# Rebuilding the first stage of a pre-norm transformer layer on eight cores: normalisation moved to ScalarE, more tiles in flight, norms of unrotated q and k

**Profiler page.** How to read it: one execution, slowest core, us unless ns; L and a number is a source line. 1 busy time by engine, 2 the same in 40 slices (tenths; PEclk the granted TensorE clock), 3 DMA queues, 4 the chain that set the end, 5 groups by cost and what they waited for, 6 DMA issues and landing times. The chain is left out here.

```text
span 2059.1 us, 32751 instructions; the slowest of 8 cores (2042.9 to 2059.1 us)
## 1 busy us (share of the span) xinstructions
PE 1795.8 (87%) x10850; PEld 655.0 (32%) x10850; DVE 890.1 (43%) x1384; ACT 1424.6 (69%) x1466; POOL 266.2 (13%) x193
## 2 busy tenths in 40 slices
PE   1556999999989999999999999898557899999799
PEld 1433223223223323323322322222123334434333
DVE  3453553553344465354345355352237332232533
ACT  1222888888878888888888878999514584674460
POOL 5882000000000000000000000000124000000600
PEclk9877999999999999999999999999879999999999
DMA  6532221221411221222122121142377110110413
GB/s 189 146 101 45 71 63 33 63 55 34 88 45 34 65 65 42 44 60 60 34 62 60 37 55 49 50 96 70 70 241 239 43 42 1 42 42 11 173 42 123
DMA packets 70333, 148.40 MB, mean 72 GB/s; under 512 B 8864, under 2 KB 29728, under 8 KB 69152
## 3 DMA queue, kind: packets, MB, share of 16 engines
q1 hardware_dynamic: 52640, 111.96, 17.1%
q0 software_dynamic: 17536, 34.36, 9.1%
HBM read 121.91 MB, written 33.55 MB: 76 GB/s over the span
## 5 line engine op out<-in xcount | busy, mean ns | idle before, releaser
L714 ACT ACTIVATE pp<-ps_s,biasM 128x1024 bf16<-128x1024 f32 x1024 | 1105.2, 1116 | 166.5 <-PE ps_s L607 150.1
L620 PE MATMUL ps_o<-pp,vb 128*64 128x512 bf16 x1024 | 414.6, 405 | 23.4 <-ACT pp L714 10.5
L604 PE MATMUL ps_s<-qb,kb 64*128 64x512 bf16 x1024 | 395.8, 387 | 31.7 <-ACT pp L714 29.8
L622 PE MATMUL ps_o<-pp,vb 128*64 128x512 bf16 x1024 | 415.5, 406 | 0.0
L607 PE MATMUL ps_s<-qb,kb 64*128 64x512 bf16 x1024 | 398.1, 389 | 0.0
L227 PE MATMUL ps_x<-XT,wqk 128*128 128x512 bf16 x768 | 252.3, 402 | 8.2 <-DVE raw L246 7.9
L628 PE MATMUL ps_d<-pp,mats 128*32 128x512 bf16 x2048 | 206.0, 392 | 0.0
L901 POOL DMA_DIRECT2D qc<-qwT_in x96 | 50.9, 531 | 1196.4 <-DVE tS L761 1196.4
L604 PEld LDWEIGHTS ps_s<-qb,kb 64*128 64x128 bf16 x1024 | 94.7, 93 | 320.6 <-issue 320.5
L620 PEld LDWEIGHTS ps_o<-pp,vb 128*64 128x64 bf16 x1024 | 108.8, 106 | 258.9 <-issue 258.9
L1154 PE MATMUL ps_m<-hT,wl 128*128 128x512 bf16 x768 | 184.6, 384 | 0.0
(11 more groups left out here) (110 smaller groups left out, 1702.3 us busy)
## 6 DMA issues: line engine op xcount, KB each, us to landing
sc<-sT_in SPq DMA_DIRECT2D x96, 256.0 KB
xt<-x_in SPq DMA_DIRECT2D x32, 512.0 KB, 4.1
swb<-raw SPq DMA_DIRECT2D x192, 64.0 KB, 2.1
qc<-qwT_in POOLq DMA_DIRECT2D x96, 128.0 KB, 4.0
w_bf<-wout SPq DMA_DIRECT2D x48, 256.0 KB, 3.6
wl<-w_bf POOLq DMA_DIRECT2D x6, 2048.0 KB, 8.8
yb<-x_in SPq DMA_DIRECT2D x16, 512.0 KB, 4.9
x2scr<-yb SPq DMA_DIRECT2D x16, 512.0 KB, 3.0
```

Of the source, the lines that this page charges most:

```text
L604: t.matmul(ps_s[:, o0:o0 + 512], kb[0:64, k0:k0 + 128], qb_[0:64, q0:q0 + 512], start=True, stop=True, tile_position=(0, 0))
L620: t.matmul(ps_o[0:64, :], vb[:, v0:v0 + 64], pp[:, b0:b0 + 512], start=(kt == 0), stop=(kt == 31), tile_position=(0, 0))
L622: t.matmul(ps_o[64:128, :], vb[:, v0 + 64:v0 + 128], pp[:, b0 + 512:b0 + 1024], start=(kt == 0), stop=(kt == 31), tile_position=(0, 64))
L714: s.activation(pp[:, (j % NPB) * 1024:(j % NPB) * 1024 + 1024], ps_s[:, (j % 2) * 1024:(j % 2) * 1024 + 1024], AF.Exp, bias=biasM[:, p % 2 ...
```

**Old kernel.**

| what | value |
|---|---|
| time, median of 3 runs | 2055.89 us (2054.52 to 2060.77) |
| profiled execution, its own time | 2060.72 us |
| its span, slowest core (core 4) | 2059.1 us (the cores: 2042.9 to 2059.1) |
| busy over the span: PE, ACT, DVE, POOL | 1795.8, 1424.6, 890.1, 266.2 us |
| busy from 0 to 200 us: PE | 90.57 us |
| busy from 0 to 200 us: DVE, ACT, POOL | 87.42, 43.46, 128.75 us |
| first matmul of scores (start of the second stage) | 192.11 us |

**Computes.**

```python
# x: (4, 4096, 1024) float32, 16 heads of 64
xn = layernorm(x)                                   # over the last axis, no gain
q, k, v = xn @ Wq.T + bq, xn @ Wk.T + bk, xn @ Wv.T + bv
q, k = rope(q), rope(k)                             # rotary position embedding
attn = softmax(q @ k.T / 8)                         # per head
x = x + (attn @ v) @ Wo.T + bo
h = layernorm(x)
for blk in range(3):                                # 4-bit weights, dequantised, plus LoRA
    y = gelu(layernorm(qlora_linear(h, 2 * blk)))
    h = qlora_linear(y, 2 * blk + 1) + h
x = x + h
```

**Change tried.** The tiles of x go in pairs (index k) through eight buffers. ScalarE takes over the normalisation as scale and shift; VectorE makes the shift `nb = -mean * rs`. The projections rotate over four PSUM banks, and VectorE evicts those of step k two steps later. GpSimd squares raw q and k (before the rotation) as soon as a group is evicted; a small matmul and a maximum for each group follow within the loop, the last group's on VectorE and behind the loop. The rotation of the fourth group of keys moves into the second stage, where the scores wait for it ahead of their 25th tile of keys. The second set of weights is loaded by GpSimd after its squares.

```diff
-NX = 6
+NX = 8
@@ GpSimd
-                    for g in range(32):
-                        g_.wait_ge(x_rs, g // 4 + 1)
-                        if g >= 4:
-                            g_.wait_ge(x_tp, g - 3)
-                        g_.tensor_scalar(
-                            out=xn[:, (g % 4) * 1024:(g % 4) * 1024 + 1024],
-                            in0=xt[:, (g % NX) * 1024:(g % NX) * 1024 + 1024],
-                            scalar1=mv[:, 2 * g:2 * g + 1], scalar2=rs[:, g:g + 1],
-                            op0=ALU.subtract, op1=ALU.mult).then_inc(x_nrm, 1)
-                        if g == 8:
-                            g_.dma_start(wqk[:, 2048:4096], wqk_in[1]).then_inc(wqk_ld[1], 16)
-                            g_.dma_start(wvb[:, 2048:4096], wv_in[1]).then_inc(wv_ld[1], 16)
+                    for r in range(5):
+                        g_.wait_ge(raw_done, r + 1)
+                        if r >= 2:
+                            g_.wait_ge(nm_done, r - 1)
+                        c0 = (r % 2) * 1024
+                        g_.tensor_tensor(sqb[:, c0:c0 + 1024], raw[:, c0:c0 + 1024],
+                                         raw[:, c0:c0 + 1024], ALU.mult).then_inc(sqg_done, 1)
+                    g_.dma_start(wqk[:, 2048:4096], wqk_in[1]).then_inc(wqk_ld[1], 16)
+                    g_.dma_start(wvb[:, 2048:4096], wv_in[1]).then_inc(wv_ld[1], 16)
                     g_.wait_ge(wqk_ld[1], 16)
                     g_.wait_ge(wv_ld[1], 16)
@@ TensorE: order of projections (V, K, Q) and norms (N) behind the transposes of pair k
+                AFTER = {k: [] for k in range(18)}
+                for tb in range(8):
+                    first, second = 2 * tb + 3, 2 * tb + 4
+                    if tb == 7:
+                        first = second = 17
+                    AFTER[first] += [("K", tb)]
+                    AFTER[first] += [("V", 2 * tb)]
+                    AFTER[second] += [("V", 2 * tb + 1)] + ([("Q", tb)] if tb < 4 else [])
+                for k, r in ((8, 0), (9, 1), (12, 2), (13, 3), (16, 4)):
+                    AFTER[k] += [("N", r)]
+                AFTER[17] = [("K", 7), ("V", 14), ("V", 15), ("N", 5)]
@@
-                                if u >= 2:
-                                    t.wait_ge(aux_free, u - 1)
+                            if u >= 4:
+                                t.wait_ge(aux_free, u - 3)
@@ ScalarE
+                    for k in range(18):
+                        if k < 16:
+                            s.wait_ge(x_mv, k + 1)
+                            s.activation(lnv[:, 2 * k:2 * k + 2], mv[:, 4 * k:4 * k + 4].rearrange(
+                                "p (t k) -> p t k", k=2)[:, :, 1], AF.Ln, bias=cols[:, 96:97])
+                            s.drain()
+                            s.activation(rs[:, 2 * k:2 * k + 2], lnv[:, 2 * k:2 * k + 2],
+                                         AF.Exp, scale=-0.5).then_inc(x_rs, 1)
+                        if 1 <= k < 17:
+                            s.wait_ge(x_nb, k)
+                            for g in (2 * k - 2, 2 * k - 1):
+                                if g >= 4:
+                                    s.wait_ge(x_tp, g - 3)
+                                s.activation(xn[:, (g % 4) * 1024:(g % 4) * 1024 + 1024],
+                                             xt[:, (g % NX) * 1024:(g % NX) * 1024 + 1024],
+                                             AF.Identity, scale=rs[:, g:g + 1],
+                                             bias=nb[:, g:g + 1]).then_inc(x_nrm, 1)
+                        if k >= 2:
+                            for g in (2 * k - 4, 2 * k - 3):
+                                s.wait_ge(x_tp, g + 1)
+                                s.activation(XT3[:, :, g * 128:(g + 1) * 128],
+                                             tbank(g).rearrange("p (c t) -> p c t", c=NCH),
+                                             AF.Identity).then_inc(x_t, 1)
@@ VectorE
+                    for k in range(16):
+                        stats(k)
+                        if k >= 1:
+                            shift(k - 1)
...
+                        if k == 9:
                             v.wait_ge(c_rope, 32)
+                            rope("K", 0, 0)
+                            rope("Q", 0, 1)
+                        if k == 13:
+                            rope("K", 1, 2)
+                            rope("Q", 1, 3)
+                        for u, (ko, kind, arg) in enumerate(order):
+                            if ko + 2 == k:
+                                evict(kind, arg, u)
+                    shift(15)
+                    for u, (ko, kind, arg) in enumerate(order):
+                        if ko + 2 >= 16 and not (kind == "N" and arg == 5):
+                            if kind == "V" and arg == 14:
+                                v.tensor_tensor(sqb[:, 1024:2048], raw[:, 1024:2048],
+                                                raw[:, 1024:2048], ALU.mult
+                                                ).then_inc(sqq_done, 1)
+                            if kind == "K" and arg == 6:
+                                v.wait_ge(rope_done, 4)
+                            evict(kind, arg, u)
+                            if kind == "V" and arg == 13:
+                                rope("K", 2, 4)
+                    norm1_max(5, NFIRST - 3)
                     bound_max(v)
+                    bound_prod(v, NFIRST - 2)
+                    bound_copy(v, NFIRST - 1)
@@ second stage
+                        if qk == 24 and p == 0:
+                            t.wait_ge(rope_done, 6)
...
+                    rope_a(v, 0, "K", 3, 5)
+                    rope_b(v, 0, "K", 3, 5, None)
```

More of the change, by code:

```diff
@@ L56, in make_plan @@
              for tb in range(8)]
-    n = sum(len(f) for f in first) + 5
+    n = sum(len(f) for f in first) + 8
     plan, unit = [], 0
@@ L72 @@
 FIRST, PLAN, NUSE = make_plan()
-NFIRST = sum(len(f) for f in FIRST) + 5
+NFIRST = sum(len(f) for f in FIRST) + 8
 def last_v_use(g):
     if g == 0:
-        return NFIRST - 5
+        return NFIRST - 8
     return max(u for (_, _, k, a, u) in PLAN[2 * g - 1] if k == "V") + 1
@@ L130, in build_nc @@
         x_rs = sem("x_rs")
+        x_nb = sem("x_nb")
         x_nrm = sem("x_nrm")
@@ L142, in build_nc @@
         sqq_done = sem("sqq_done")
+        sqg_done = sem("sqg_done")
+        nm_done = sem("nm_done")
         mx_done = sem("mx_done")
@@ L212, in xbank, with proj_mm @@
                 return ps_x[:, (u % 2) * 512:(u % 2) * 512 + 512]
-            def proj_mm(t, p, kind, arg, m, u):
+            def proj_mm(t, p, kind, arg, m, u, bank):
                 last = None
@@ L220, in proj_mm @@
                     last = t.matmul(
-                        xbank(u)[:, j * 256:j * 256 + 256],
+                        bank[:, j * 256:j * 256 + 256],
                         XT[:, c * T + tok:c * T + tok + 128],
@@ L227, in proj_mm @@
                     last = t.matmul(
-                        xbank(u), wqk[:, w0:w0 + 128],
+                        bank, wqk[:, w0:w0 + 128],
                         XT[:, m * T + arg * 512:m * T + arg * 512 + 512],
@@ L232, in proj_mm, with evict_proj @@
                     last.then_inc(aux_full, 1)
-            def evict_proj(v, p, kind, arg, u):
+            def evict_proj(v, p, kind, arg, u, bank):
                 v.wait_ge(aux_full, u + 1)
@@ L239, in evict_proj, with evict_raw @@
                         vb[:, (p % 2) * 8192 + arg * 512:(p % 2) * 8192 + arg * 512 + 512],
-                        xbank(u)).then_inc(aux_free, 1)
-            def evict_raw(v, p, kind, arg, u, r):
+                        bank).then_inc(aux_free, 1)
+            def evict_raw(v, p, kind, arg, u, r, bank):
                 v.wait_ge(aux_full, u + 1)
@@ L246, in evict_raw @@
                 v.tensor_scalar(
[L247 removed]
+                    out=raw[:, c0:c0 + 512], in0=bank,
                     scalar1=(col_bq(p) if kind == "Q" else col_bk(p)), scalar2=None,
@@ L351, in build_nc @@
                 xn = sb(e1, "xn", [128, 4 * 1024], BF16)
-                st = sb(e1, "st", [128, 32 * 12], F32)
+                st = sb(e1, "st", [128, 4 * 12], F32)
                 mv = sb(e1, "mv", [128, 64], F32)
+                nb = sb(e1, "nb", [128, 32], F32)
                 lnv = sb(e1, "lnv", [128, 32], F32)
@@ L356, in build_nc, with ybank @@
                 b1s = sb(e1, "b1s", [128, 4], F32)
-                onesf = sb(e1, "onesf", [128, 128], F32)
                 ps_t = e1.enter_context(nc.psum_tensor("ps_t", [128, 1024], F32))
+                ps_y = e1.enter_context(nc.psum_tensor("ps_y", [128, 1024], F32))
                 ps_b = e1.enter_context(nc.psum_tensor("ps_b", [128, 512], F32))
                 b1 = e1.enter_context(nc.Block())
+                onesf = sqb[:, 0:256].bitcast(F32)
                 def tbank(g):
                     return ps_t[:, (g % 2) * 512:(g % 2) * 512 + 512].bitcast(BF16)
```

(126 more changed lines are left out.)

28 lines of the change are left out of this document (3 added, 25 removed).

**Forecast.** GpSimd was taken to bound the first stage before, a 15.5 us loop per two steps after. Start near 18 us, steps, 8 us rotations and a 10 us tail put the scores near 155 us, 37 us earlier: 2018 us, range 1996 to 2040.

**Effect.** Run time went down by 1.8%.

The kernel after takes 2019.68 us (median of 4 runs, 2018.92 to 2022.32) against 2057.16 us before (median of 4 runs): ratio 0.982, 95% interval 0.9805 to 0.9835, 37.5 us less. Nearly all of it is in the first stage: the scores of the second stage begin, as the median of the eight cores, at 155.5 us in place of 191.5 us, 36.0 us earlier. What follows is about as long as before: on the slowest core 2020.4 - 155.8 = 1864.6 us against 2059.1 - 192.1 = 1867.0 us.

A forecast was written before the change was run, and what follows sets the result against it.

The forecast's parts named there:

- The step that failed: First stage before: GpSimd bounds it, 122.9 us of normalisations plus 36.8 us idle make 160 us, 10 us per pair.
- ScalarE's step: First stage after: two normalisations of 1.0 us, two copies, about 1 us for logarithm, exponential and waits: 5 us.
- The loop of two steps: First stage after: TensorE 6.5, eviction 1, statistics 3 and ScalarE 5 bound it, about 15.5 us per two steps.
- the 11 us a step: First stage after, if handoffs between engines cost more: scores start near 214 us and the kernel takes 2078 us.
- K was taken at 3.6 us: TensorE in the first stage: about one K or Q projection in most steps, 3.6 us.
- The first three steps: Start of the first stage after: 5 us for each of the first three steps, from a start near 18 us.
- The two pairs of rotations: VectorE in the first stage after: 8 us for the two pairs of rotations.
- the last keys' eviction: Late in the first stage after: K7, the last keys, is evicted at about 145 us.
- the sum: First stage after: its pieces and the tail put the start of the scores near 155 us, 37 us earlier.
- The tail behind the last keys' eviction: End of the first stage: one square, one maximum and the bound are left, about 10 us instead of 18.9.
- The attention: Second stage: the attention keeps its own pace.
- the deferred rotation: Second stage: the rotation moved there has 24 tiles of time.

**Why the prediction came out right, and which of its steps were wrong.**

The prediction was 2018 us, range 1996 to 2040, with the scores at about 155 us; measured were 2019.68 us and 155.5 us. The time was right; its account of what bounded the kernel before was right for part of the stage only.

The main cause is that the first stage of the kernel before had two limits close together, and the change lifts both. One is a loop through three engines that each work in order: VectorE evicts projections and only then takes statistics; these release the logarithm on ScalarE, behind which stand the copies to XT; the copies release the transposes and projections on TensorE, and these the evictions. From the thirteenth tile on a turn took 17 to 19 us for four tiles, and after the change 14.2 us, because the new order puts half as many projections and statistics into it and lets the rest run beside it. The other limit is GpSimd's own work, 15.1 to 16.0 us per four tiles: it ran its first twelve tiles without a wait, and waited 15.8 us for the loop in the other twenty. The stretch of the normalisations shrank from 139.9 to 114.8 us; that is 25.1 us, and the waits for the loop were only 15.8 us of it. With the new order and GpSimd still normalising, the scores began 23.7 us earlier than before; with ScalarE normalising, the other 12.3 us came.

That the loop is what paces the kernel after is shown by a run with only VectorE's statistics taken one pair earlier: a turn fell to 11.6 us, the scores began 17.8 us sooner, and the kernel took 2000.52 us in place of 2019.68 (0.9687 of the time of before).

Point by point:

- The step that failed: that GpSimd bounded the whole stage, with its 36.8 us of waiting added to 122.9 us of work to make 10 us per pair. 21.0 of the 36.8 us lay ahead of its first tile, so that its stretch was 139.9 us, 8.7 us per pair; the other 15.8 us were waits of 1.6 to 4.6 us a group for the loop. With ScalarE normalising and nearly all else as before, the kernel was 0.42% slower and the turn 21 to 23 us: the move alone gains nothing, and ScalarE itself stands in the loop. With GpSimd normalising, the statistics a group earlier and eight buffers, the kernel before gained 0.36%: GpSimd then ran its first twenty tiles without a wait, in 76.5 us instead of 85.0.
- The engine still counts once the order is new. With GpSimd normalising in the new order the scores began at 167.8 us: 23.7 of the 36.0 us were there without ScalarE, and GpSimd, busy from 20 to 152 us with 1.19 us of gaps, held the rest, 12.3 us. So the two parts go together: the order shortens the loop, and ScalarE lets the pace follow it.
- ScalarE's step was put at 5 us, with 1.0 us a normalisation. It measured 1.23 us a normalisation and 4.59 us a step where nothing was waited for.
- The loop of two steps was put at 15.5 us, made of 6.5 for TensorE, 1 for an eviction, 3 for statistics and 5 for ScalarE. It measured 14.2 to 14.8 us, of the same pieces, so about 7.1 us a step; the 11 us a step at which the kernel would have become slower did not come. The recipe was right; having found this loop for the kernel after, I did not ask whether the kernel before already had it.
- K was taken at 3.6 us. Behind idle stretches it was (8 matmuls of 512 columns in 3.50 us at 44.28 us), and 1.9 us in the dense end of the stage. Over 80 to 100 us the mean granted clock was 0.74 of full speed, a stretch partly at 1.2 and partly at 2.4 GHz, with TensorE idle for 6.9 us ahead of the transposes at 92.08 us; these 16 took 1.92 us, and the 16 at 98.45 us, behind dense work, 1.07 us. The Trainium skill, in "TensorE: Matmul & The Clock Gate", section "What's actually happening", says that the clock is halved by default and that activity releases it; these rows agree.
- The first three steps, put at 15 us, took 16.7 (17.29 to 34.02 us), with 6.3 us of VectorE's wait for the small matmul of bias sums in them. The two pairs of rotations, put at 8 us, lengthened their turns from 14.2 to 20.6 and 18.3 us, 10.5 us in all: VectorE stood 7.6 and 5.4 us for the swap transfers ahead of 4.0 us of work each time. Both were put too small and the loop too large, and the last keys' eviction came at 147.55 us instead of 145; the tail, put 1.75 us too long, made up for most of that. That the sum met the start of the scores within 0.5 us is luck.
- The tail behind the last keys' eviction, put at 10 us, took 8.25 instead of 18.85 us. It comes straight off the end: one square, one norm and one maximum are left behind it. This was read from the trace; no run changed it alone. With GpSimd normalising in the new order it was 7.7 us too (on the slowest core).
- The attention kept its length, 1864.6 against 1867.0 us on the slowest core; the deferred rotation cost nothing that can be seen.
- More buffers and banks are not the cause: with six and two, in the new order, the scores began 3.4 us later than with eight and four.

What stays open is how the 23.7 us of the order divide. By the traces of the slowest cores, 22.6 us apart, 3.9 us are an earlier first tile (19.96 against 23.84 us), 9.7 us the shorter stretch (130.1 against 139.9 us) and 9.0 us what follows the last tile; the tail and the finer steps were not run apart, and neither were eight buffers in the kernel before with nothing else changed.

**What to carry to other kernels.**

An engine that is busy most of the time and is waited for need not be the only bound: subtract its wait ahead of the first piece, then follow one turn of the pipeline from a wait to the same wait a turn later, through every in-order engine, and see whether the engine stands in it. Moving its work to an engine that does stand in the loop gave nothing here (0.42% slower); shortening the loop (smaller steps, the producer's work ahead of the consumer's on the shared engine) did, until the busy engine or the buffers bound. And before an order is changed, put the buffers into the loop: the same reordering lost 0.5% with six buffers and gained 0.4% with eight.

**What the hardware showed beside this.**

A tiny VectorE instruction lasted as long as a GpSimd one that began just before it. The shift `nb` (128 x 2 elements, two inputs in SBUF) takes 0.14 us as a rule; in the run with VectorE's statistics taken a pair ahead two of them met GpSimd's squares (timeline, core 5):

```profile
55.47 1.89 POOL L412 TENSOR_TENSOR sqb<-raw 128x1024 bf16<-128x1024 bf16 x1 [52.68 <-DVEq L254]
56.54 0.84 DVE L536 SCALAR_TENSOR_TENSOR nb<-mv,rs 128x2 f32<-128x2 f32 x1
...
61.75 1.89 POOL L412 TENSOR_TENSOR sqb<-raw 128x1024 bf16<-128x1024 bf16 x1 [4.39 <-DVEq L254]
61.76 1.90 DVE L536 SCALAR_TENSOR_TENSOR nb<-mv,rs 128x2 f32<-128x2 f32 x1 [0.20 <-issue]
```

Both end with the square (57.38 and 57.36, 63.66 and 63.64 us), and ScalarE's normalisation waited 1.63 us for the second. The Trainium skill, in "SBUF — State Buffer", section "Who interferes with whom", says that a VectorE instruction with two inputs in SBUF contends with a GpSimd instruction that reads SBUF, that the lock on the shared ports is exclusive, and that the order of issue decides who blocks; these rows agree.
